# Down products in halves between the expert units, with their weights in a second buffer

## The diff under test

The steps of a block go unit 0, unit 1, first down half of the block before, unit 2, second down half, unit 3. The two down pieces lie in a buffer of their own, `ringd`, at the start of the arena, where the last pair's keys and values lay (`kt1`, `vx1`). Those of block 0 are loaded when the last attention product is done, ahead of the store of output tile 12; the other loads are issued in the order in which PE wants the pieces.

```diff
 def expert_steps():
     for b in range(NBK):
-        st.append(("gu", b, 0))
+        st += [("gu", b, 0), ("gu", b, 1)]
         if b:
             st.append(("dn", b - 1, 0))
-        st += [("gu", b, u) for u in range(1, 4)]
-    return st + [("dn", NBK - 1, 0)]
+        st.append(("gu", b, 2))
+        if b:
+            st.append(("dn", b - 1, 1))
+        st.append(("gu", b, 3))
+    return st + [("dn", NBK - 1, 0), ("dn", NBK - 1, 1)]
...
-        ring = at("ring", NPIECE * 8 * D, BF16, 82240)
+        ring = at("ring", 4 * 8 * D, BF16, 82240)
+        ringd = at("ringd", 2 * 8 * D, BF16, 0)
...
+                tile, sl = (ring, pc) if pc < 4 else (ringd, pc - 4)
                 E.indirect_dma_start(
-                    out=ring[:, pc * 8 * D:(pc + 1) * 8 * D], out_offset=None, in_=d_wsc,
+                    out=tile[:, sl * 8 * D:(sl + 1) * 8 * D], out_offset=None, in_=d_wsc,
...
             for t in range(TQ):
+                if t == TE:
+                    E.wait_ge(t_pv, NSTEP)
+                    load_ring(0, 4)
+                    load_ring(0, 5)
                 E.wait_ge(v_out, t + 1)
                 E.dma_start(out=d_out[t * 128:(t + 1) * 128, :],
...
             E.wait_ge(a_xf, TQ - TE)
-            load_ring(0, 4)
-            load_ring(0, 5)
             for b in range(NBK):
                 if b + 1 < NBK:
                     load_ring(b + 1, 0)
+                    load_ring(b + 1, 1)
                 if b:
                     load_ring(b, 4)
-                    load_ring(b, 5)
                 if b + 1 < NBK:
-                    load_ring(b + 1, 1)
                     load_ring(b + 1, 2)
                 if b:
+                    load_ring(b, 5)
                     add_block(b - 1)
                 if b + 1 < NBK:
                     load_ring(b + 1, 3)
...
# TensorE: one half of the down product for each step
-                    for j in range(2):
-                        E.wait_ge(d_w[4 + j], 16 * (b + 1))
-                        for f in range(8):
-                            fc = 8 * j + f
...
-                        mm.then_inc(t_dp, 1)
+                    E.wait_ge(d_w[4 + u], 16 * (b + 1))
+                    for f in range(8):
+                        fc = 8 * u + f
...
+                    mm.then_inc(t_dp, 1)
...
# ScalarE and VectorE: the output of a block after its second half
-                else:
+                elif u == 1:
                     E.wait_ge(t_dp, 2 * (b + 1))
```

More of the change, by code:

```diff
@@ L890, in prog_tensor @@
                 else:
[L891 to L896, removed]
-                    for j in range(2):
-                        E.wait_ge(d_w[4 + j], 16 * (b + 1))
-                        for f in range(8):
-                            fc = 8 * j + f
[L901 to L905, removed]
-                        mm.then_inc(t_dp, 1)
+                    if u == 0:
+                        E.wait_ge(v_hid, 4 * (b + 1))
+                        if b >= 2:
+                            E.wait_ge(v_y0, b - 1)
+                            E.wait_ge(a_y, b - 1)
+                        elif b == 0:
+                            E.wait_ge(v_y, TQ - TE)
+                    E.wait_ge(d_w[4 + u], 16 * (b + 1))
+                    for f in range(8):
+                        fc = 8 * u + f
+                        ho = (b % 2) * FC * BT + fc * BT
+                        for dh in range(2):
+                            wo = (u * 8 + f) * D + dh * 512
+                            mm = E.matmul(acc[(b % 2) * 2 + dh], hidb[:, ho:ho + BT], ringd[:, wo:wo + 512],
+                                          start=(fc == 0), stop=(fc == FC - 1))
+                    mm.then_inc(t_dp, 1)
         def prog_scalar(E):
```

## What the kernel has to compute

```python
xn = layernorm(x)                                  # x: 2 x 8192 x 1024
attn = layernorm(xn + attention(xn)) * gamma + beta   # 16 heads of 64
p = softmax(xn @ gate_w)                           # 8 experts
top_p, top_i = top_k(p, 2); top_p /= top_p.sum()
gate, up = split(xn @ gate_up_w[e])                # 1024 -> 2 x 2048, for each expert e
expert_out[e] = (silu(gate) * up) @ down_w[e]      # 2048 -> 1024
out = x + attn + sum over the two chosen e of top_p * expert_out[e]
```

## Where the time went without the edit

| what | value |
|---|---|
| time, median of 3 | 3117.89 us (3115.73 to 3238.1) |
| the profiled execution | 3106.68 us, span 3105.1 us (core 3) |
| spans of the 8 cores | 3051.7 us (core 5) to 3105.1 us (core 3); core 7 3097.9 |
| PE busy over the span | 2898.5 us (93%) |
| ACT, DVE, POOL busy | 70%, 20%, 15% |
| PE waits for `ring` from 2290 us on, by core 0 to 7 | 13.7, 13.6, 22.3, 26.5, 4.3, 3.2, 25.3, 29.1 us |
| one down product of 32 matmuls, undisturbed | 6.91 us |
| moved by the queue of the `ring` loads (q0) on core 3 | 101.41 MB from 2300 us on |

### One profiled run, no edit

One profiled execution on the slowest core, in us unless ns is written; L12 is line 12 of the kernel. 1 busy time (PEld: TensorE's weight loads), 2 busy tenths in 40 slices (PEclk: granted clock), 3 DMA queues, 4 the chain that ended last, 5 costly groups with the idle time before them and its releaser, 6 DMA issues.

```text
span 3105.1 us, 90919 instructions; the slowest of 8 cores (3051.7 to 3105.1 us)
## 1 busy us (share of the span) xinstructions
PE 2898.5 (93%) x38146; PEld 1811.3 (58%) x38146; DVE 616.6 (20%) x1075; ACT 2186.1 (70%) x2446; POOL 475.8 (15%) x529
## 2 busy tenths in 40 slices
PE   5689999999999999999999998888799999999998
PEld 3455555555555555555555554444478777777886
DVE  6731111111111111111111110344411111111111
ACT  6789999999999999999999999988211111111111
POOL 1000000011001000000000001011233333333332
PEclk9799999999999999999999999999899999999999
DMA  9863326767657666675574554111466475466461
GB/s 280 284 214 129 137 66 137 161 132 159 145 135 157 157 146 148 140 161 125 135 158 116 134 140 137 36 69 56 116 162 161 106 197 150 85 187 173 85 171 14
DMA packets 136392, 434.84 MB, mean 140 GB/s; under 512 B 77056, under 2 KB 77264, under 8 KB 103744
## 3 DMA queue, kind: packets, MB, share of 16 engines
q0 software_dynamic: 67888, 264.64, 37.6%
q1 hardware_dynamic: 68112, 164.38, 17.9%
HBM read 852.55 MB, written 169.66 MB: 329 GB/s over the span
## 4 chain that ended last, share of the span: by engine, by line
PE 79%; DMA 8%; ACT 6%; issue 3%; DVE 3%; SPq 0%; DVEq 0%; POOLq 0%; ACTq 0%; POOL 0%; another core or an unknown queue 0%
PE psB L761 21%; PE psA L743 19%; PE psA L886 15%; PE psK L665 6%; PE psV L673 6%; DMA ring<-wsc,widx 5%; ACT pt L962 5%; PE psB L904 4%; DMA xst<-x 2%; PE psK L904 2%; PE psV L904 2%; PE psK L669 2%; PE psK L819 1%; PE psV L819 1%; ACT xnTs L932 0%
## 5 line engine op out<-in xcount | busy, mean ns | idle before, releaser
L962 ACT ACTIVATE pt<-psA 128x1024 bf16<-128x1024 f32 x2048 | 1909.8, 1047 | 66.5 <-PE psA L743 58.9
L761 PEld LDWEIGHTS psB<-vx,pt 128*128 128x128 bf16 x16384 | 615.2, 98 | 504.3 <-issue 504.1
L761 PE MATMUL psB<-vx,pt 128*128 128x65 bf16 x16384 | 863.4, 195 | 31.7 <-DVE cx L1258 19.7
L743 PE MATMUL psA<-qt,kt 64*128 64x512 bf16 x4096 | 804.1, 388 | 29.9 <-ACT pt L962 27.2
L886 PE MATMUL psA<-xtb,ring 128*128 128x128 bf16 x9984 | 574.3, 220 | 29.4 <-DMA ring<-wsc,widx 21.5
L886 PEld LDWEIGHTS psA<-xtb,ring 128*128 128x128 bf16 x9984 | 568.8, 99 | 40.9 <-issue 31.5
L743 PEld LDWEIGHTS psA<-qt,kt 64*128 64x128 bf16 x4096 | 202.6, 92 | 423.8 <-issue 335.7
L999 ACT ACTIVATE silb<-psA 128x512 f32<-128x512 f32 x156 | 93.1, 597 | 491.1 <-PE psA L886 491.1
L665 PE MATMUL psK<-xnTs,wqkv 128*128 128x512 bf16 x1024 | 373.0, 398 | 13.5 <-DVE kt L1024 8.5
L673 PE MATMUL psV<-wqkv,xnTs 128*128 128x128 bf16 x4096 | 365.6, 219 | 0.3 <-issue 0.3
L584 POOL DMA_INDIRECT ring<-wsc,widx x234 | 233.4, 997 | 561.7 <-PE psA L886 332.0
(11 more groups left out here) (183 smaller groups left out, 1137.2 us busy)
## 6 DMA issues: line engine op xcount, KB each, us to landing
xnTs<-xnT SPq DMA_DIRECT2D x91, 1024.0 KB
wsc<-gate_up POOLq DMA_DIRECT2D x64, 1024.0 KB, 9.8
xst<-x SPq DMA_DIRECT2D x64, 512.0 KB, 14.3
wsc<-down POOLq DMA_DIRECT2D x32, 1024.0 KB, 9.3
xnT<-xnTs SPq DMA_DIRECT2D x16, 1024.0 KB, 10.3
xs<-zero POOLq DMA_DIRECT2D x13, 792.0 KB, 4.7
xre<-x SPq DMA_DIRECT2D x16, 512.0 KB, 3.4
out<-outst POOLq DMA_DIRECT2D x16, 512.0 KB, 3.4
```

Of the source, the lines that this page charges most:

```text
L743: mm = E.matmul(psA[:, o:o + 512], kt[p % 2][hh * 64:hh * 64 + 64, kc * 128:(kc + 1) * 128], qt_[p % 2][hh * 64:hh * 64 + 64, qb * 512:(qb ...
L761: mm = E.matmul(psB[:, hh * 512 + j * 65:hh * 512 + j * 65 + 65], pt[:, po:po + 128], vx[p % 2][:, vo:vo + 65], start=(kc == 0 and j == 0) ...
L962: E.activation(pt[:, (g % 4) * 1024:(g % 4 + 1) * 1024], psA[:, (g % 2) * 1024:(g % 2 + 1) * 1024], AF.Exp, bias=EXP_BIAS, scale=0.125).th ...
```

## On the chip

Slower: a run takes 1.8% more time than it did.

| kernel | median | lowest | ratio to before |
|---|---|---|---|
| before | 3119.62 us | 3115.73 us | |
| changed | 3198.81 us | 3156.16 us | 1.0175, 95% interval 1.0098 to 1.0252 |

A forecast was written before the change was run, and what follows sets the result against it. The prediction took PE to bound the expert stage, losing time only at expert changes. Gains of 30 us there and 7.5 us at the stage's start, about 38 us, took 3117.9 to 3080 us; forecast 3079, 8 in 10 between 3058 and 3096.

The forecast's parts named there:

- PE sets the end: Expert stage: a block is four gate/up units in 14.3 us and a down product in 6.9 us; other engines mostly idle.
- what can be won are its waits at the seven changes of expert: Expert changes: core 3 waits 26.5 us for pieces; waits and clock make 37 us between cores, about 30 us of it gained.
- a piece costs about 8 us of the load queue: Load queue at an expert change: each 2 MB piece was taken to cost about 8 us of queue.
- the fourth comes 0.5 to 1.5 us late: Expert change, slow cores: fourth gate/up piece still 0.5 to 1.5 us late, leaving 5 to 10 us of the 37.
- the new order gives the later pieces enough room: Expert change: second gate/up piece issued one down product earlier, each down half wanted about 7 us later, down halves in time.
- The price of demanding them closer together: Slower case, expert stage: closer demand of all cores slows every piece, waits grow by half; with held-back stores about 3135 us.
- the early down loads free 7.5 us at the start of the stage: Start of expert stage: block 0's two down pieces, loaded during the output tiles, no longer delay block 1; 7.5 us of PE.
- the prediction's fear that these loads would hold back the stores of the last output tiles: Slower case, stage start: two early down loads delay the last output tiles' stores in the same queue; with closer demand about 3135 us.

## Looking back

### Why the prediction was wrong

The prediction was 3079 us (3058 to 3096), a gain of 38 us. The changed kernel took 3198.81 us in the median; the ratio of 1.0175 stands on times of 3156.16 to 3182.93 us, against 3115.73 to 3121.35 us. So it lost some 55 us.

- **That PE sets the end, and that what can be won are its waits at the seven changes of expert: right.** PE's busy time did not move (2898.5 and 2898.7 us). What moved is its idle time: in the same 790 us of the expert stage (2240 to 3030 us) on core 1 it is 15 us before and 93 us after, and over the eight cores 19 and 80 us on average.
- **That a piece costs about 8 us of the load queue, in the new order as in the old, so that the fourth comes 0.5 to 1.5 us late: this is the step that failed.** I took the rate of the old order's changes and used it for an order in which transfers meet in other pairs. The sum has no term for the transposed load of a block's token rows, which starts within 1 us of the fourth piece. In the changed kernel the DMA engines stay busy for 12 to 18 us at six of the seven changes on core 1, and move 40 to 119 GB/s in place of about 300. At the first of them the piece lands 31.7 us after its issue, where it took 21.5 us on the slowest core before, and PE waits 13.7 us for it; before, no wait for a piece after 2290 us was longer than 5.3 us. The size of 8 us was not what failed: at the 277 to 303 GB/s of a change of expert without transposed loads, a piece of 2.1 MB takes some 7 us by my estimate. What failed is that the other transfers were given no price.
- **The main cause: the transposed load of a block's token rows collides with the load of a weight piece.** With the transposed loads left out from block 3 on, and everything else of the change kept, no core waits more than 1.0 us for a piece after 2240 us, a change of expert runs at 277 to 303 GB/s, and the kernel took 3067.89 us against 3171.49 us with them. Of 1120 windows of 6 us (all cores, 2240 to 3080 us), those with busy DMA engines and under 100 GB/s number 72 in the changed kernel, 1 in the kernel before and 0 without the transposed loads. With nothing left out, and the fourth piece held back until the transposed load has landed, there is 1 such window, and the piece lands 22.4 us after the moment at which it would have been issued, in place of 31.7. The time still came to 3151.19 and 3167.64 us, since that is again too late for PE. With the transposed loads issued two units later they start beside the second piece, the stall moved there, and the time rose to 3224.34 us.
- **The accumulating store of a block's output makes it worse.** With the stores left out and the transposed loads kept, the kernel took 3099.47 us, and 16 such windows are left. So the store is not needed for the collision, but without it most of the loss is gone.
- **That the new order gives the later pieces enough room: right, without the transposed loads.** The same 3067.89 us show it, with 3.9 us of idle time on average in the 790 us, and between the first and the last down product core 3 takes 812.5 us where it took 852.8. The price of demanding them closer together, which the prediction feared as the strongest way to a slower kernel, was not paid.
- **That the early down loads free 7.5 us at the start of the stage: right, with a second collision in wait.** From the last attention product to the first down product the kernel before takes 66 us on average over the cores. With the old order put back and only the early loads and the buffer kept, it takes 58 us, though the whole kernel took 0.998 of the time before (0.9952 to 1.0009). In the changed kernel, where one gate/up unit of 3.6 us more stands in between, it takes 58 to 69 us on six cores and 84 us on cores 5 and 7. There the prediction's fear that these loads would hold back the stores of the last output tiles came true. The chain of waits of core 5 and the wait of its first gate/up unit read:

```profile
2174.34 39.08 DMA out<-outst
```
```profile
PE psA L893 <- DMA xtb<-xs: 25.2, 1, 25.2
```

  A store that took 2.9 us on that core before takes 39.1 us, in the same stretch as two down pieces and the first transposed loads, and PE stands for 25.2 us until the token rows are there. It is not the main cost: on five other cores such a store took 15.7 to 24.8 us, and on core 1, the slowest, the way to the first down product was 62.6 us, against 64.6 before.
- **The granted clock adds to it.** At the end of the long wait of core 1, with PE idle, it stands at 0.53 and then 0.50 in two windows of 6 us, and it is 0.94 over core 1's 790 us, against 0.99 before.

What stays open is why the pair collides in the new order only. In the old order a transposed load that starts beside the fourth piece does no harm, when it starts at the end of the block or one unit later (ratio 0.9991). In the new order it does harm with the accumulating store and, more seldom, without it. With the second piece issued later, together with the third, the waits for pieces are 35 us on average over the cores and 14 of the 1120 windows are such low ones, which is between the two kernels. So neither the store nor the load queue's backlog alone is the condition, and none that I tried is. It also stays open whether the order of PE's steps or that of the loads brings it about, as no run put back only one of them in whole.

The Trainium skill, "DMA: Bandwidth & Descriptors", section "Rules for kernel authors", says that DMAs started from different engines all run on the same 16 DMA engines and interleave there. The trace agrees: the pieces come from GpSimd's queue, the transposed loads from SyncE's, and one slows the other. In the same section it says of soundness that "A transpose next to ordinary DMAs needs nothing". In time it can need a lot, as the stretches of 40 to 119 GB/s show; where the page and this measurement are read for time, the measurement decides.

### What to carry to other kernels

A rate read from one order of transfers does not hold for another. When a change moves the moment of a large load, list every other transfer that will be in flight at that moment, the transposed ones first, and count their collision as a risk with a price of its own. Read the DMA share and the GB/s of short windows together: engines that are fully busy at a fifth of their rate for longer than the small transfers take by themselves (6 us here) are a collision, not a lack of bandwidth. And to tell who collides, leave one partner out; holding one back until the other has landed shows the same, but its wait for the landing can cost as much as it saves, most of all in a queue that then holds up every load behind it.

### What the runs showed of the hardware that was not expected

- A transposed load of 128 token rows (128 x 1024 values of 2 bytes, 0.26 MB) and a piece of 2 MB, in flight together, can bring all DMA engines of a core from about 300 to 66 GB/s for 10 us and more, with a busy share over 1. Issued after the transposed load had landed, the piece took 9.9 us.
- Whether it happens hangs on the order and on timing: without the accumulating stores PE was idle for 0.1 us on core 4 and for 51.8 us on core 2, in the same 790 us and with the same program.
- A store of 0.5 MB that takes 2.9 us on a core took 39.1 us there in such a stretch.
- An accumulating store and a transposed load with no weights beside them keep the DMA engines at a share of 0.83 to 1.37 for 6 us, and move 80 to 201 GB/s.
